# Eight f32 products in place of f16 triples in the last part of a minGRU and expert kernel, and seven products of zeros between its waits

## The chip, the cores and the metric

The kernel runs as one program on the 8 cores of one Trainium2 chip. Two cores share a sequence of 1024 tokens: each writes 512 of them, and the second core of a pair recomputes what it needs of the first half. The time is the device time in microseconds (us) of the slowest core. PE is TensorE, DVE VectorE, ACT ScalarE, POOL GpSimd, SP the engine that issues most transfers.

## The reference, cut to what matters

All of it is float32. For each sequence `b`, six rows `sa, ca, ga, sb, cb, gb` come from `silu(c) @ wmod`; both gates are kept at 0.25 or more in magnitude.

```python
h = layernorm(x) * (1 + ca) + sa
x_in = silu(h @ W1 + b1);  skip = silu(h @ W2 + b2)
z = sigmoid(x_in @ Wz + bz);  ht = x_in @ Wh + bh
s[t] = (1 - z[t]) * s[t-1] + z[t] * ht[t]          # scan over the tokens
x = x + ga * ((skip + s) @ Wo + bo)                # "output" and first residual
h = layernorm(x) * (1 + cb) + sb
xa = layernorm(h, ln_g, ln_b) @ attn_w + attn_b + h      # "attention"
y = gelu(xa @ w1[e] + b1[e]) @ w2[e] + b2[e]       # expert e, fixed per 256 tokens
x = x + gb * gelu(y @ next_w + next_b)
```

## The kernel before

A matrix product with f16 operands is made of three: every float32 operand `v` is split into `hi` (v rounded to f16) and `lo` (v - hi in f16), the weights after multiplication by 64 (`WSCALE`), and PE adds `w_hi v_hi + w_lo v_hi + w_hi v_lo` into one PSUM bank. The result is 64 times too large and is scaled by 1/64 where it is read. ACT or DVE makes `hi`, DVE or POOL makes `lo`.

Each core's 512 own tokens go through the back half in three parts (`PARTS`): part 0 has tokens 0 to 255 (two tiles of 128), part 1 has 256 to 383, part 2, the last (`LAST`), 384 to 511. The scan runs over 512 channels in four blocks `j`, so an output product of a tile is four blocks deep.

The order on every engine is written out by hand, one list per engine, and an engine takes its list strictly in order; semaphores (`s_...`) tie the lists together. What follows on each part, with the lines that matter:

- `summed(p, j)` (DVE, L639): `s32 = hs / 64 + skip`, written to `s32`, which lies in the tile `wh_raw`. Then `mixed_high` (ACT, L447) makes `s_hi` and `mixed_low` (POOL L324 or DVE L731) makes `s_lo`.
- `output_block(p, j)` (PE, L1036 and L1040): the three products with `wo`. For parts 0 and 1 the residual `xg` is added on DVE by `residual1` (L647). For the last part PE puts `64 * xg` into the bank first (`residual_start`, L1049, an f32 product with `ident64`), and DVE reads the statistics straight from the bank.
- `stats2`, `moments2`, `variance2` (DVE, L559, L564, L570), `rsqrt` (POOL, L312), `centred2` (DVE, L669), `modulated2` (DVE, L676) give `h2`, and the same three with `rsqrt` once more the second normalisation's `rstd`.
- `turn_h2(p)` (PE, L1054) transposes `h2` into a bank; `turned2_high` (ACT, L451) and `turned2_low` (DVE, L700) make `h2T_hi` and `h2T_lo`; `attention(p)` (PE, L1064) multiplies them by the split `wa`. `attended(p)` (DVE, L693) makes `xa`.
- `attention_turn(p)` (PE, L1074) transposes `xa`; `attended_high` (ACT, L455) and `attended_low` (DVE, L700) split it; `expand_high`, `expand_low` (PE, L1086, L1087, L1094) are the expert's first product, `contract_high`, `contract_low` (L1104, L1109) its second, `next_high`, `next_low` (L1128, L1133) the last one.

PE's list of the tail is: output of part 1, `turn_h2(0)`, `next_bias_product` (L1140), `residual_start`, output blocks 0 and 1 of part 2, `attention(0)`, output blocks 2 and 3, `attention_turn(0)`, `turn_h2(1)`, expansion of part 0, `attention(1)`, `turn_h2(2)`, and on through the expert. DVE's list around it is: `summed(2, 2)`, `summed(2, 3)`, `stats2(1)`, `turned2_low(0)`, `moments2(1)`, `mixed_low(2, 2)`, `variance2(1)`, `centred2(1)`, `next_bias_column`, `attended(0)`.

`keep_busy(psum, count)` (L928) issues `count` products of zeros (512 columns, f16) into a bank that nobody reads then; the kernel calls it 15 times' worth at the start of the program, none later.

Of the kernel before, what the change touches and what calls it, by code (L numbers as in the profile page):

```python
# [48 lines left out]
HIGH_ON_DVE = ((0, 0), (0, 1), (0, 2), (1, 0), (1, 1), (1, 2), (1, 3), (2, 0), (2, 1), (2, 2))  # L49

# [27 lines left out]
def build_program():  # L78
# [12 lines left out]
    with ExitStack() as ctx:  # L91
        def sb(name, shape, dt=F32):
            return ctx.enter_context(nc.sbuf_tensor(name, shape, dt))
# [24 lines left out]
        w_hi = {n: sb(f"{n}_hi", [P, b, c], F16) for n, (b, c) in WEIGHTS.items()}  # L118
        w_lo = {n: sb(f"{n}_lo", [P, b, c], F16) for n, (b, c) in WEIGHTS.items()}

        ident, ident64 = sb("ident", [P, P]), sb("ident64", [P, P])
# [38 lines left out]
        h2T_hi, h2T_lo = sb("h2T_hi", [P, N], F16), sb("h2T_lo", [P, N], F16)  # L160
# [11 lines left out]
        s_w_hi = {n: sem(f"s_hi_{n}") for n in WEIGHTS}  # L172
        s_w_lo = {n: sem(f"s_lo_{n}") for n in WEIGHTS}
# [24 lines left out]
        s_s_lo = [[sem(f"s_s_lo_{p}_{j}") for j in range(J)] for p in range(len(PARTS))]  # L198
        s_o_psum, s_x1, s_last_x1, s_u2 = sem("s_o_psum"), sem("s_x1"), sem("s_last_x1"), sem("s_u2")
        s_h2, s_xa = sem("s_h2"), sem("s_xa")  # L200
        s_h2T_psum, s_h2T_hi, s_h2T_lo = sem("s_h2T_psum"), sem("s_h2T_hi"), sem("s_h2T_lo")
# [99 lines left out]
        def _(pool):  # L301
# [62 lines left out]
            pool.wait_ge(s_ident, 1)  # L364
            nc.gpsimd.tensor_scalar(ident64[:], ident[:], WSCALE, 1.0, ALU.mult, ALU.mult)
# [11 lines left out]
            for j in range(2):  # L377
                mixed_low(2, j)
            mixed_low(2, 3)
# [13 lines left out]
        def _(act):  # L393
# [45 lines left out]
            def last_residual1():  # L439

                act.wait_ge(s_u2, PT)
                nc.scalar.activation(x1[:, part_tiles(LAST)], by_tile(out_bank[LAST], LAST), ACT.Copy, scale=UNSCALE
                                     ).then_inc(s_last_x1, 1)
# [5 lines left out]
            def turned2_high(p):  # L449
                act.wait_ge(s_h2T_psum, p + 1)  # L450
                nc.scalar.activation(h2T_hi[:, part_cols(p)], turn_bank[p][:, 0:width(p)], ACT.Copy).then_inc(s_h2T_hi, 1)  # L451
# [45 lines left out]
            act.wait_ge(s_wa_ready, 2)  # L497
            split_hi("wa")
# [19 lines left out]
            for j in range(2):  # L518
                mixed_high(2, j)
            turned2_high(0)  # L520
            for j in range(2, 4):
                mixed_high(2, j)
            attended_high(0)
            turned2_high(1)
            last_residual1()
            expanded(0, range(2))
            turned2_high(2)
# [17 lines left out]
        def _(dve):  # L545
# [116 lines left out]
            def variance2(p):  # L662
                variance(2, PARTS[p], EPS * WSCALE * WSCALE if p == LAST else EPS)
# [21 lines left out]
            def variance3(p):  # L685
                variance(3, PARTS[p], EPS, WSCALE * WSCALE)
# [16 lines left out]

            def turned2_low(p):
                psum_low(turn_bank[p], 1.0, h2T_hi, h2T_lo, s_h2T_hi, p, s_h2T_lo)
# [106 lines left out]
            for n in ("up0", "dn0", "wn", "up1", "dn1", "wa"):  # L812
                split_lo(n)
# [55 lines left out]
            turned2_low(0)  # L869
            moments2(1)  # L870
            mixed_low(2, 2)
# [13 lines left out]
            turned2_low(1)  # L885
# [7 lines left out]
            turned2_low(2)  # L893
# [22 lines left out]
        def _(pe):  # L916
# [109 lines left out]
            def output_block(p, j):  # L1026
# [4 lines left out]
                pe.wait_ge(s_s_hi[j], p + 1)  # L1031
                psum = [out_bank[p][:, tile_cols(i - PARTS[p].start)] for i in PARTS[p]]
                at = [tile_cols(i) for i in PARTS[p]]
                for k, w in enumerate((w_hi, w_lo)):
                    for i in range(len(PARTS[p])):
                        nc.tensor.matmul(psum[i], s_hi[:, j, at[i]], w["wo"][:, j], start=(j, k, i) == (0, 0, 0) and p < LAST,  # L1036
                                         stop=False)
                pe.wait_ge(s_s_lo[p][j], 1)
                for i in range(len(PARTS[p])):
                    mm = nc.tensor.matmul(psum[i], s_lo[:, j, at[i]], w_hi["wo"][:, j], start=False,  # L1040
                                          stop=j == J - 1 and i == len(PARTS[p]) - 1)
# [3 lines left out]
            def residual_start():  # L1045

                pe.wait_ge(s_xg, PT)
                pe.wait_ge(s_b, J * (LAST + 1) + 3)
                nc.tensor.matmul(out_bank[LAST][:, 0:D], ident64[:], xg[:, PT - 1], start=True, stop=False)  # L1049
# [7 lines left out]
            def attention(p):  # L1057

                pe.wait_ge(s_h2T_lo, p + 1)
                psum = [turn_bank[p][:, tile_cols(i - PARTS[p].start)] for i in PARTS[p]]  # L1060
                passes = ((h2T_hi, w_hi), (h2T_hi, w_lo), (h2T_lo, w_hi))
                for k, (v, w) in enumerate(passes):
                    for i in range(len(PARTS[p])):
                        mm = nc.tensor.matmul(psum[i], v[:, tile_cols(PARTS[p].start + i)], w["wa"][:, 0],  # L1064
                                              start=k == 0 and i == 0, stop=k == 2 and i == len(PARTS[p]) - 1)
                mm.then_inc(s_attn_psum, 1)
# [135 lines left out]
            residual_start()  # L1202
            for j in range(2):
                output_block(2, j)
            attention(0)
            for j in range(2, 4):
                output_block(2, j)
            attention_turn(0)
            turn_h2(1)
            expand_high(0, 0)  # L1210
# [106 lines left out]
```

## Time and profile before

| | us |
|---|---|
| median of 2 runs (86.89 and 88.25) | 87.57 |
| the profiled execution | 87.11 |
| its span, on the slowest core (core 4) | 85.6 |
| spans of the 8 cores | 83.0 to 85.6 |
| PE, DVE, ACT, POOL busy on that core | 75.6, 67.6, 45.9, 32.2 |

The span goes from the first to the last instruction of a core; the profiled execution's own time is 1.5 us longer than the span of its slowest core. In all views times are counted from the start of the core's span. Where a view gives a TensorE clock, 1.00 (or 9 in the row of digits) is 2.4 GHz and 0.50 is 1.2 GHz. Matmuls are pipelined: a duration of 0.22 us includes the drain, and the distance between the starts of two neighbours is what one costs in a dense stretch.

### The profile page before, as it was taken

How to read it: one execution, taken by the hardware profiler on the slowest of the kernel's cores; microseconds unless marked ns; L12 is line 12 of the kernel's file. 1: busy time of each engine (PE TensorE's matmuls, PEld its weight loads, DVE VectorE, ACT ScalarE, POOL GpSimd, SP SyncE). 2: the span in 40 equal slices, each digit the busy share in tenths (PEclk: the TensorE clock that was granted, in tenths of full speed). 3: DMA queues.
4: the chain of work that ended last, by engine and by line, in shares of the span. 5: the costliest groups of instructions: out<-in, count | busy, mean ns of one | idle time of the engine just before them, and what ended most of it. 6: DMA issues, size and time to landing. Idle time of an engine off the chain costs nothing.

```text
span 85.6 us, 2151 instructions; the slowest of 8 cores (83.0 to 85.6 us)
## 1 busy us (share of the span) xinstructions
PE 75.6 (88%) x612; PEld 50.5 (59%) x612; DVE 67.6 (79%) x188; ACT 45.9 (54%) x107; POOL 32.2 (38%) x53
## 2 busy tenths in 40 slices
PE   1969986769999999999999999999999946999950
PEld 0326432534444454444468898999999833788820
DVE  2283369599999998999999328988999999779950
ACT  0602531597999931797004731384297624469840
POOL 4054069929019980000000000444257655456500
PEclk9999999999999999999999999999999999589999
DMA  0969999989300000000000000000000000000012
GB/s 2 180 129 246 249 278 419 252 251 288 115 4 0 0 0 0 0 0 0 0 8 0 0 0 0 4 8 4 0 8 0 0 0 4 0 0 8 4 61 61
DMA packets 3467, 5.52 MB, mean 65 GB/s; under 512 B 512, under 2 KB 1792, under 8 KB 3456
## 3 DMA queue, kind: packets, MB, share of 16 engines
q1 hardware_dynamic: 3024, 5.06, 21.3%
q10 hardware_dynamic: 432, 0.33, 1.6%
q8 instruction: 5, 0.08, 0.4%
q14 instruction: 6, 0.05, 0.2%
HBM read 5.13 MB, written 0.26 MB: 63 GB/s over the span
## 4 chain that ended last, share of the span: by engine, by line
PE 62%; DVE 12%; DMA 9%; issue 8%; ACT 2%; SPq 1%; POOL 1%; DVEq 0%; ACTq 0%
PE bank L919 14%; PE bank L923 14%; PE bank L920 14%; DMA x_all<-x 9%; PE bank L1104 2%; PE bank L956 2%; DVE hs L631 2%; DVE bb L613 2%; PE bank L1086 2%; DVE stats L559 2%; PE bank L1087 2%; PE bank L1094 2%; PE bank L1109 1%; POOL rstd L312 1%; PE bank L947 1%
## 5 line engine op out<-in xcount | busy, mean ns | idle before, releaser
L324 POOL TENSOR_TENSOR s_lo<-wh_raw,s_hi 128x128 f16<-128x128 f32 (+1 forms) x10 | 6.1, 606 | 27.7 <-ACT s_hi L447 27.7
L920 PE MATMUL bank<-xin_hi,wh_lo 128*128 128x128 f16 (+2 forms) x64 | 16.0, 273 | 0.0
L919 PE MATMUL bank<-xin_hi,wh_hi 128*128 128x128 f16 (+2 forms) x64 | 16.0, 273 | 0.0
L923 PE MATMUL bank<-xin_lo,wh_hi 128*128 128x128 f16 (+2 forms) x64 | 15.9, 273 | 0.0
L920 PE MATMUL bank<-xin_hi,wz_lo 128*128 128x128 f16 (+2 forms) x64 | 15.9, 273 | 0.0
L919 PE MATMUL bank<-xin_hi,wz_hi 128*128 128x128 f16 (+2 forms) x64 | 15.9, 273 | 0.0
L923 PE MATMUL bank<-xin_lo,wz_hi 128*128 128x128 f16 (+2 forms) x64 | 15.9, 273 | 0.0
L434 ACT ACTIVATE z<-bank,cols_sb 128x128 f32<-128x128 f32 (+2 forms) x16 | 7.6, 473 | 8.4 <-PE bank L923 8.3
L312 POOL TENSOR_TENSOR rstd<-var_eps,minus_half 128x2 f32<-128x2 f32 (+1 forms) x10 | 7.2, 720 | 10.9 <-DVE var_eps L570 10.9
L613 DVE SCALAR_TENSOR_TENSOR bb<-bank,bh,z 128x128 f32<-128x128 f32 (+2 forms) x16 | 7.4, 464 | 3.4 <-PE bank L923 3.4
L928 PE MATMUL bank<-zeros 128*128 128x512 f16 x15 | 6.9, 628 | 1.9 <-DVE zeros L771 1.9
L447 ACT ACTIVATE s_hi<-wh_raw 128x128 f16<-128x128 f32 (+1 forms) x12 | 4.1, 345 | 7.9 <-DVE wh_raw L639 7.9
L318 POOL TENSOR_TENSOR xin_lo<-hs,xin_hi 128x512 f16<-128x512 f32 x4 | 6.4, 1631 | 4.2 <-ACT xin_hi L418 4.2
L436 ACT ACTIVATE a<-bank,minus_bz 128x128 f32<-128x128 f32 (+2 forms) x16 | 7.6, 474 | 0.0
L919 PEld LDWEIGHTS bank<-xin_hi,wz_hi 128*128 128x128 f16 x64 | 6.3, 98 | 2.2
L923 PEld LDWEIGHTS bank<-xin_lo,wh_hi 128*128 128x128 f16 x64 | 6.3, 98 | 2.1
L919 PEld LDWEIGHTS bank<-xin_hi,wh_hi 128*128 128x128 f16 x64 | 6.3, 98 | 2.1
L923 PEld LDWEIGHTS bank<-xin_lo,wz_hi 128*128 128x128 f16 x64 | 6.3, 98 | 2.1
L920 PEld LDWEIGHTS bank<-xin_hi,wh_lo 128*128 128x128 f16 x64 | 6.3, 98 | 2.1
L920 PEld LDWEIGHTS bank<-xin_hi,wz_lo 128*128 128x128 f16 x64 | 6.3, 98 | 2.1
L551 DVE SCALAR_TENSOR_TENSOR wh_lo<-wh_raw,wh_hi 128x512 f16<-128x512 f32 x4 | 6.3, 1642 | 0.0
L631 DVE TENSOR_TENSOR_SCAN hs<-a,bb 128x512 f32<-128x512 f32 x4 | 4.9, 1226 | 0.7 <-DVE bb L613 0.5
(155 smaller groups left out, 175.2 us busy)
## 6 DMA issues: line engine op xcount, KB each, us to landing
wz_raw<-wz SPq DMA_DIRECT2D x2, 512.0 KB, 9.2
wh_raw<-wh SPq DMA_DIRECT2D x2, 512.0 KB, 11.5
w_raw<-w SPq DMA_DIRECT2D x2, 256.0 KB, 6.6
up_raw<-up SPq DMA_DIRECT2D x2, 256.0 KB, 11.7
dn_raw<-dn SPq DMA_DIRECT2D x2, 256.0 KB, 11.6
x_all<-x SPq DMA_DIRECT2D x1, 256.0 KB, 7.5
wmod_sb<-wmod SPq DMA_DIRECT2D x1, 256.0 KB, 7.9
wo_raw<-wo SPq DMA_DIRECT2D x1, 256.0 KB, 12.1
```

Of the source, the lines that this page charges most:

```text
L312: nc.gpsimd.tensor_tensor(rstd[n][:, at], var_eps[n][:, at], minus_half[:, 0:len(tiles)], ALU.pow).then_inc(s_rstd[n], 1)
L318: nc.gpsimd.tensor_tensor(xin_lo[:, j, N:], xin_plane(1, j), xin_hi[:, j, N:], ALU.subtract).then_inc(s_xin_lo1, 1)
L324: nc.gpsimd.tensor_tensor(s_lo[:, j, at], s32[:, j, at], s_hi[:, j, at], ALU.subtract).then_inc(s_s_lo[p][j], 1)
L434: nc.scalar.activation(z[:, j, at], gate_bank(grp, j), ACT.Sigmoid, scale=UNSCALE, bias=cols[:, C_BZ + j:C_BZ + j + 1]).then_inc(s_z, 1)
L436: nc.scalar.activation(a[:, j, at], gate_bank(grp, j), ACT.Sigmoid, scale=-UNSCALE, bias=minus_bz[:, j:j + 1]).then_inc(s_a, 1)
L551: nc.vector.scalar_tensor_tensor(out=w_lo[n][:, at], in0=(source or raw[n])[:, at], scalar=WSCALE, in1=w_hi[n][:, at], op0=ALU.mult, op1=A ...
L613: nc.vector.scalar_tensor_tensor(out=bb[:, j, at], in0=hidden_bank(grp, j), scalar=bh64[:, j:j + 1], in1=z[:, j, at], op0=ALU.add, op1=ALU ...
L631: nc.vector.tensor_tensor_scan(hs[:, j, GROUPS[grp]], a[:, j, at], bb[:, j, at], state, ALU.mult, ALU.add).then_inc(s_scan, 1)
L919: nc.tensor.matmul(psum, w_hi[n][:, block, w_cols], v_hi, start=first, stop=False)
L920: nc.tensor.matmul(psum, w_lo[n][:, block, w_cols], v_hi, start=False, stop=False)
L923: return nc.tensor.matmul(psum, w_hi[n][:, block, w_cols], v_lo, start=False, stop=final)
L928: nc.tensor.matmul(psum[:], zeros[:, 0:P], zeros[:], start=True, stop=True)
```

## The change

The last part's output product and all of attention take their float32 operands as they are. So:

- `output_block(2, j)` is one f32 product of `s32` and `wo_gated`; it waits for `summed`. `mixed_high` and `mixed_low` of part 2 go (ACT four, POOL three, DVE one). `residual_start` uses `ident` instead of `ident64`, and what reads that bank does without the factor 64.
- `attention(p)` is one f32 product per tile with `raw["wa"]`; ACT copies the turned `h2` as f32 (`turned2`), and DVE's three `turned2_low` go. The factor 64 leaves `variance3`.
- The split of `wa` (ACT and DVE) and `ident64` (POOL) go.
- PE gets seven products of zeros into `bank[0]`: one behind `attention(0)`, four behind the last output block, one behind `attention_turn(0)`, one behind `turn_h2(1)`; and a wait for `s_x1` ahead of output part 2, since `bank[0]` held part 0's output.

```diff
...
@@ -361,8 +362,6 @@
             rsqrt(1, 3, X_SETS[3])
             split_hi("wz", range(J))
             split_hi("wh", range(J))
-            pool.wait_ge(s_ident, 1)
-            nc.gpsimd.tensor_scalar(ident64[:], ident[:], WSCALE, 1.0, ALU.mult, ALU.mult)
             own_low()
             for j in range(2):
                 mixed_low(0, j)
@@ -374,9 +373,6 @@
             biased(0)
             mixed_low(1, 3)
             rsqrt(3, 0, PARTS[0])
-            for j in range(2):
-                mixed_low(2, j)
-            mixed_low(2, 3)
             rsqrt(2, 1, PARTS[1])
             biased(1)
             rsqrt(2, 2, PARTS[2])
@@ -439,16 +435,16 @@
             def last_residual1():
 
                 act.wait_ge(s_u2, PT)
-                nc.scalar.activation(x1[:, part_tiles(LAST)], by_tile(out_bank[LAST], LAST), ACT.Copy, scale=UNSCALE
+                nc.scalar.activation(x1[:, part_tiles(LAST)], by_tile(out_bank[LAST], LAST), ACT.Copy
                                      ).then_inc(s_last_x1, 1)
 
             def mixed_high(p, j):
                 act.wait_ge(s_sum, J * p + j + 1)
                 nc.scalar.activation(s_hi[:, j, part_cols(p)], s32[:, j, part_cols(p)], ACT.Copy).then_inc(s_s_hi[j], 1)
 
-            def turned2_high(p):
+            def turned2(p):
                 act.wait_ge(s_h2T_psum, p + 1)
-                nc.scalar.activation(h2T_hi[:, part_cols(p)], turn_bank[p][:, 0:width(p)], ACT.Copy).then_inc(s_h2T_hi, 1)
+                nc.scalar.activation(h2T[:, part_cols(p)], turn_bank[p][:, 0:width(p)], ACT.Copy).then_inc(s_h2T, 1)
 
             def attended_high(p):
                 act.wait_ge(s_xa_psum, p + 1)
@@ -494,8 +490,6 @@
             load_table(ACT.Sigmoid)
             for n in ("up0", "dn0", "wn", "up1", "dn1"):
                 split_hi(n)
-            act.wait_ge(s_wa_ready, 2)
-            split_hi("wa")
             act.wait_ge(s_wo_gated, 1)
             nc.scalar.activation(w_hi["wo"][:], wo_gated[:], ACT.Copy, scale=WSCALE).then_inc(s_w_hi["wo"], 1)
             gate_planes(0)
@@ -515,16 +509,12 @@
             mixed_high(1, 3)
             gate_planes(3, (3,))
             load_table(ACT.Gelu)
-            for j in range(2):
-                mixed_high(2, j)
-            turned2_high(0)
-            for j in range(2, 4):
-                mixed_high(2, j)
+            turned2(0)
             attended_high(0)
-            turned2_high(1)
+            turned2(1)
             last_residual1()
             expanded(0, range(2))
-            turned2_high(2)
+            turned2(2)
             expanded(0, (2,))
             attended_high(1)
             expanded(0, (3,))
@@ -660,7 +650,7 @@
                 moments(2, PARTS[p])
 
             def variance2(p):
-                variance(2, PARTS[p], EPS * WSCALE * WSCALE if p == LAST else EPS)
+                variance(2, PARTS[p])
 
             def centred2(p):
 
@@ -683,7 +673,7 @@
                 moments(3, PARTS[p])
 
             def variance3(p):
-                variance(3, PARTS[p], EPS, WSCALE * WSCALE)
+                variance(3, PARTS[p])
 
             def attended(p):
 
@@ -700,9 +690,6 @@
                 nc.vector.scalar_tensor_tensor(out=lo[:, part_cols(p)], in0=psum[:, 0:width(p)], scalar=scale,
                                                in1=hi[:, part_cols(p)], op0=ALU.mult, op1=ALU.subtract
                                                ).then_inc(s_lo_made, 1)
-
-            def turned2_low(p):
-                psum_low(turn_bank[p], 1.0, h2T_hi, h2T_lo, s_h2T_hi, p, s_h2T_lo)
 
             def attended_low(p):
                 psum_low(attend_bank[p], 1.0, xa_hi, xa_lo, s_xa_hi, p, s_xa_lo)
@@ -809,7 +796,7 @@
             gate_rows()
             gate_residual1()
             attention_bias()
-            for n in ("up0", "dn0", "wn", "up1", "dn1", "wa"):
+            for n in ("up0", "dn0", "wn", "up1", "dn1"):
                 split_lo(n)
             split_lo("wo", wo_gated)
             dve.wait_ge(s_bias, 2)
@@ -866,9 +853,7 @@
             for j in range(2, 4):
                 summed(2, j)
             stats2(1)
-            turned2_low(0)
             moments2(1)
-            mixed_low(2, 2)
             variance2(1)
             centred2(1)
             next_bias_column()
@@ -882,7 +867,6 @@
             moments3(1)
             attended_low(0)
             variance3(1)
-            turned2_low(1)
             modulated2(2)
             stats3(2)
             attended(1)
@@ -890,7 +874,6 @@
             up_high(0, 0)
             variance3(2)
             up_high(0, 1)
-            turned2_low(2)
             up_low(0, 1)
             attended_low(1)
             attended(2)
@@ -1028,15 +1011,20 @@
                     if p == 0:
                         pe.wait_ge(s_w_lo["wo"], 1)
                         pe.wait_ge(s_b, J)
-                pe.wait_ge(s_s_hi[j], p + 1)
+                if p < LAST:
+                    pe.wait_ge(s_s_hi[j], p + 1)
+                else:
+                    pe.wait_ge(s_sum, J * p + j + 1)
                 psum = [out_bank[p][:, tile_cols(i - PARTS[p].start)] for i in PARTS[p]]
                 at = [tile_cols(i) for i in PARTS[p]]
-                for k, w in enumerate((w_hi, w_lo)):
+                if p == LAST:
+                    mm = nc.tensor.matmul(psum[0], s32[:, j, at[0]], wo_gated[:, j], start=False, stop=j == J - 1)
+                for k, w in enumerate((w_hi, w_lo) if p < LAST else ()):
                     for i in range(len(PARTS[p])):
-                        nc.tensor.matmul(psum[i], s_hi[:, j, at[i]], w["wo"][:, j], start=(j, k, i) == (0, 0, 0) and p < LAST,
-                                         stop=False)
-                pe.wait_ge(s_s_lo[p][j], 1)
-                for i in range(len(PARTS[p])):
+                        nc.tensor.matmul(psum[i], s_hi[:, j, at[i]], w["wo"][:, j], start=(j, k, i) == (0, 0, 0), stop=False)
+                if p < LAST:
+                    pe.wait_ge(s_s_lo[p][j], 1)
+                for i in range(len(PARTS[p]) if p < LAST else 0):
                     mm = nc.tensor.matmul(psum[i], s_lo[:, j, at[i]], w_hi["wo"][:, j], start=False,
                                           stop=j == J - 1 and i == len(PARTS[p]) - 1)
                 if j == J - 1:
@@ -1046,7 +1034,7 @@
 
                 pe.wait_ge(s_xg, PT)
                 pe.wait_ge(s_b, J * (LAST + 1) + 3)
-                nc.tensor.matmul(out_bank[LAST][:, 0:D], ident64[:], xg[:, PT - 1], start=True, stop=False)
+                nc.tensor.matmul(out_bank[LAST][:, 0:D], ident[:], xg[:, PT - 1], start=True, stop=False)
 
             def turn_h2(p):
                 for i in PARTS[p]:
@@ -1056,13 +1044,11 @@
 
             def attention(p):
 
-                pe.wait_ge(s_h2T_lo, p + 1)
-                psum = [turn_bank[p][:, tile_cols(i - PARTS[p].start)] for i in PARTS[p]]
-                passes = ((h2T_hi, w_hi), (h2T_hi, w_lo), (h2T_lo, w_hi))
-                for k, (v, w) in enumerate(passes):
-                    for i in range(len(PARTS[p])):
-                        mm = nc.tensor.matmul(psum[i], v[:, tile_cols(PARTS[p].start + i)], w["wa"][:, 0],
-                                              start=k == 0 and i == 0, stop=k == 2 and i == len(PARTS[p]) - 1)
+                pe.wait_ge(s_wa_ready, 2)
+                pe.wait_ge(s_h2T, p + 1)
+                for i in range(len(PARTS[p])):
+                    mm = nc.tensor.matmul(turn_bank[p][:, tile_cols(i)], h2T[:, tile_cols(PARTS[p].start + i)], raw["wa"][:, 0],
+                                          start=i == 0, stop=i == len(PARTS[p]) - 1)
                 mm.then_inc(s_attn_psum, 1)
 
             def attention_turn(p):
@@ -1200,13 +1186,18 @@
             turn_h2(0)
             next_bias_product()
             residual_start()
+            pe.wait_ge(s_x1, 1)
             for j in range(2):
                 output_block(2, j)
             attention(0)
+            keep_busy(bank[0], 1)
             for j in range(2, 4):
                 output_block(2, j)
+            keep_busy(bank[0], 4)
             attention_turn(0)
+            keep_busy(bank[0], 1)
             turn_h2(1)
+            keep_busy(bank[0], 1)
             expand_high(0, 0)
             expand_low(0, 0)
             attention(1)
```

## Rows read from the trace of the kernel before

**Rows 1.** The page, part 2: TensorE clock granted in each of 40 equal slices, in tenths

```profile
PEclk9999999999999999999999999999999999589999
```

**Rows 2.** The list of cores: span of each core and its mean granted TensorE clock

```profile
core 0: 83.0 us, clock 0.991
core 1: 84.5 us, clock 0.998
core 2: 84.8 us, clock 0.977
core 3: 85.1 us, clock 0.977
core 4: 85.6 us, clock 0.980
core 5: 83.7 us, clock 0.979
core 6: 83.7 us, clock 0.991
core 7: 85.4 us, clock 0.980
```

**Rows 3.** Busy time by stretch (stretch, length, PE busy, clock): cores 1, 2, 3, 4, 7

```profile
...
72.30:75.70 3.40, 3.28 (x31) 1.00 0.00 0
...
72.30:75.70 3.40, 3.40 (x29) 0.72 0.00 0
...
72.30:75.70 3.40, 3.40 (x25) 0.69 0.00 0
...
72.30:75.70 3.40, 3.40 (x18) 0.50 0.00 0
...
72.30:75.70 3.40, 3.40 (x20) 0.56 0.00 0
```

**Rows 4.** Timeline of PE on core 1 (start, duration, instruction)

```profile
67.69 0.46 PE L1049 MATMUL bank<-xg,ident 128*128 128x128 f32 x2
```

**Rows 5.** Timeline of PE on core 4, with idle time before and its releaser

```profile
67.56 0.46 PE L1049 MATMUL bank<-xg,ident 128*128 128x128 f32 x2
67.86 0.22 PE L1036 MATMUL bank<-wo_hi,s_hi 128*128 128x128 f16 x1
67.92 0.22 PE L1036 MATMUL bank<-wo_lo,s_hi 128*128 128x128 f16 x1
...
69.90 0.27 PE L1064 MATMUL bank<-wa_hi,h2T_hi 128*128 128x128 f16 x2 [0.68 <-DVE h2T_lo L700]
...
71.01 0.56 PE L1074 MATMUL bank<-ident,xa 128*128 128x128 f32 x2 [0.28 <-DVE xa L693]
...
72.30 0.37 PE L1086 MATMUL bank<-xa_hi,up_hi 128*128 128x256 f16 x1 [0.27 <-ACT xa_hi L455]
```

**Rows 6.** Busy time by stretch on core 4, PE alone (columns as in rows 3)

```profile
67.86:72.30 4.44, 2.49 (x24) 1.00 0.01 2
20.00:67.00 47.00, 47.00 (x435) 1.00 0.05 15
```

**Rows 7.** Timeline of DVE on core 4

```profile
69.14 0.29 DVE L559 BATCH_NORM_STATS2 stats<-x 128x6 f32<-128x128 f32 x1
69.34 0.41 DVE L700 SCALAR_TENSOR_TENSOR h2T_lo<-bank,h2T_hi 128x256 f16<-128x256 f32 x1
69.67 0.18 DVE L564 BATCH_NORM_AGGREGATE mean_var<-stats 128x2 f32<-128x6 f32 x1
69.75 0.27 DVE L731 TENSOR_TENSOR s_lo<-wh_raw,s_hi 128x128 f16<-128x128 f32 x1
69.95 0.15 DVE L570 TENSOR_SCALAR var_eps<-mean_var 128x1 f32<-128x1 f32 x1
...
70.51 0.61 DVE L693 SCALAR_TENSOR_TENSOR xa<-bank,rstd,h_biased 128x128 f32<-128x128 f32 x2
```

**Rows 8.** Timeline of PE on core 4, four products of 512 columns

```profile
18.69 1.03 PE L951 MATMUL bank<-xm_hi,w_lo 128*128 128x512 f16 x4
```

More of the change, by code:

```diff
@@ L49 @@
 HIGH_ON_DVE = ((0, 0), (0, 1), (0, 2), (1, 0), (1, 1), (1, 2), (1, 3), (2, 0), (2, 1), (2, 2))
+WHOLE = ("wa",)
 GROUPS = (slice(0, N),) + tuple(slice(N + r.start * P, N + r.stop * P) for r in PARTS)
@@ L117, in build_program @@
         raw = {n: sb(f"{n}_raw", [P, b, c]) for n, (b, c) in WEIGHTS.items()}
-        w_hi = {n: sb(f"{n}_hi", [P, b, c], F16) for n, (b, c) in WEIGHTS.items()}
-        w_lo = {n: sb(f"{n}_lo", [P, b, c], F16) for n, (b, c) in WEIGHTS.items()}
-        ident, ident64 = sb("ident", [P, P]), sb("ident64", [P, P])
+        w_hi = {n: sb(f"{n}_hi", [P, b, c], F16) for n, (b, c) in WEIGHTS.items() if n not in WHOLE}
+        w_lo = {n: sb(f"{n}_lo", [P, b, c], F16) for n, (b, c) in WEIGHTS.items() if n not in WHOLE}
+        ident = sb("ident", [P, P])
         ones = sb("ones", [P, P])
@@ L159, in build_program @@
         ab_part, h2_biased = sb("ab_part", [P, D]), sb("h2_biased", [P, PT, D])
-        h2T_hi, h2T_lo = sb("h2T_hi", [P, N], F16), sb("h2T_lo", [P, N], F16)
+        h2T = sb("h2T", [P, N])
         xa_hi, xa_lo = sb("xa_hi", [P, N], F16), sb("xa_lo", [P, N], F16)
@@ L171, in build_program @@
         s_raw = {n: [sem(f"s_raw_{n}_{k}") for k in range(2 if n in ("wz", "wh") else 1)] for n in WEIGHTS}
-        s_w_hi = {n: sem(f"s_hi_{n}") for n in WEIGHTS}
-        s_w_lo = {n: sem(f"s_lo_{n}") for n in WEIGHTS}
+        s_w_hi = {n: sem(f"s_hi_{n}") for n in WEIGHTS if n not in WHOLE}
+        s_w_lo = {n: sem(f"s_lo_{n}") for n in WEIGHTS if n not in WHOLE}
         s_stored, s_last_stored = sem("s_stored"), sem("s_last_stored")
@@ L197, in build_program @@
         s_s_hi = [sem(f"s_s_hi_{j}") for j in range(J)]
-        s_s_lo = [[sem(f"s_s_lo_{p}_{j}") for j in range(J)] for p in range(len(PARTS))]
+        s_s_lo = [[sem(f"s_s_lo_{p}_{j}") for j in range(J)] for p in range(LAST)]
         s_o_psum, s_x1, s_last_x1, s_u2 = sem("s_o_psum"), sem("s_x1"), sem("s_last_x1"), sem("s_u2")
         s_h2, s_xa = sem("s_h2"), sem("s_xa")
-        s_h2T_psum, s_h2T_hi, s_h2T_lo = sem("s_h2T_psum"), sem("s_h2T_hi"), sem("s_h2T_lo")
+        s_h2T_psum, s_h2T = sem("s_h2T_psum"), sem("s_h2T")
         s_attn_psum = sem("s_attn_psum")
```

## The prediction

> **What bounds the kernel now.** I read the page first. In its row of granted clocks PE has the full clock nearly everywhere (nines) and about half of it for a slice and a half near the end [rows 1]. So there are two questions: what holds PE in front of that place, and what the low clock costs.
>
> The list of cores comes next, since the time is that of the slowest core. The spans run from 83.0 to 85.6 us; the longest are those of cores 4, 7, 3, 2 and 1, in this order [rows 2]. The mean clock in that list does not say who lost it at the end, so I took the stretch from 72.3 to 75.7 us of these five [rows 3]: core 4 was granted 0.50 in all of it (1.2 GHz), core 7 0.56, core 3 0.69 and core 2 0.72, while core 1 had 1.00 (2.4 GHz). The four slowest cores are those whose clock fell; core 1 (84.5), which kept it, comes next, and cores 0, 5 and 6 end at 83.7 or before.
>
> What that fall costs is read from two cores that were level before it. The product that starts the last residual (L1049) begins at 67.56 us on core 4 and at 67.69 on core 1 [rows 4, 5]. From there core 4 needs 85.6 - 67.56 = 18.0 us to its end, core 1 84.5 - 67.69 = 16.8 us. Core 4 was ahead by 0.13 and ends 1.1 behind: the fall costs 1.2 us on a core that has it whole.
>
> What PE did before it fell: on core 4 it was busy for the whole 47 us from 20 to 67 [rows 6]. Then come long holes: the first attention products start at 69.90 after 0.68 us of idle for DVE's `h2T_lo`, the turn of `xa` at 71.01 waits for DVE's `xa`, the expansion at 72.30 waits for ACT's `xa_hi` [rows 5]. From 67.86 to 72.30 PE is busy for 2.49 of 4.44 us, drains included [rows 6]; its 18 f16 products, at 0.06 each, and its three transposes are less than 2 us of streaming. The clock went down at the end of this stretch. Core 1 has the same holes and kept its clock, so it is a matter of where the holes fall, core by core.
>
> What holds PE in these holes is DVE, which works without a break there: stats, `h2T_lo`, moments, `s_lo`, variance, and `xa` at 70.51 [rows 7]. Once PE has the expansion, the work is dense and PE sets the end on every core.
>
> **The change part by part.**
>
> *The splits that go.* For the last part, ACT's four `s_hi`, POOL's three `s_lo` and DVE's one disappear; for attention, DVE's three `h2T_lo`. Far earlier, the f16 pair of `wa` (one ACT and one DVE instruction) and POOL's `ident64` go. PE is busy without a gap from 20 to 67 us [rows 6], so nothing early can reach the end; if that cover were gone, each is one instruction, of the size of the `h2T_lo` row (0.41 us) or less. What counts is DVE between the statistics of part 1 and `xa`. Taken out are `h2T_lo` (69.34 to the next start at 69.67, 0.33 us) and `s_lo` (69.75 to 69.95, 0.20 us) [rows 7]: 0.53 us of DVE. But both lie where DVE would wait for itself. Moments follow their statistics: stats start at 69.14 and last 0.29, so they end at 69.43. Variance started 0.10 after the end of moments (69.67 + 0.18 = 69.85, then 69.95), so 0.10 is what a result takes to be seen. Without the two: moments at 69.53, over at 69.71, variance at 69.81 instead of 69.95. So `xa` moves up by 0.14 us, not by 0.53. Bounds: 0 and 0.53; I take 0.14, since both rows that it rests on are on this very spot. The `h2T_lo` of parts 1 and 2 lie behind the expansion, where PE sets the pace: nothing taken.
>
> *f32 products.* The last output is four f32 products in place of twelve f16 ones, attention four in place of twelve. The nearest row of an f32 product of 128 columns is L1049: from 67.56 to the next start at 67.86, 0.30 us; an f16 one takes 0.06 (67.86 to 67.92) [rows 5]. So 0.30 replaces 0.17, 0.13 more each. Six of the eight (four outputs, two attention products of part 0) fall into the holes: outputs 0 and 1 from 67.86 to 68.46, attention 0 to 69.06, and outputs 2 and 3 can start when DVE's sums are there, a little before stats at 69.14, and end at about 69.8. PE then is ready 1 us before `xa`, so they cost nothing; without the hole they would cost 0.8. The other two (attention of parts 1 and 2) lie in dense PE work, the first of them in front of a transpose that waits for DVE. I take 0.13 for the two together; bounds 0 and 0.26. By the Trainium skill, "FP8 and Floating Point Precision", section TensorE Precision Notes, a true f32 product is four passes through the array; at the f16 step of 0.056 that would be 0.22 us instead of the row's 0.30, and the term 0.05 instead of 0.13. I stay with the row.
>
> *Seven products of zeros.* Each has 512 columns. Four with 512 columns take 1.03 us together with the drain of the last [rows 8], so at most 0.26 each and nearer 0.21 as a step. One stands behind attention 0 (69.06 to 69.3, the sums of outputs 2 and 3 are then ready, so it may push these by 0.1 to 0.2). Four stand behind output 3 and in front of the turn of `xa`: from about 69.9 to 70.75. PE turned `xa` at 71.01, and would now at 70.87. So they end 0.1 us before the wait does. The next is behind that turn, in front of the turn of `h2` part 1, the last in front of the expansion, which waits for ACT until 72.16; the two need 0.43 of the 1.3 us between, and the two turns 0.4. Cost: 0 as long as every block ends before its wait. If one is caught by its wait it costs up to 0.26; two such, 0.5, is my upper bound. Queued behind them on PE are the turn, ACT's `xa_hi` and then the whole expansion, so what is late here is late at the end.
>
> What they do: six f32 products at 0.30 (1.8 us), seven of zeros at 0.21 (1.5) and the transposes fill nearly 3.7 of the 4.4 us from 67.86 to 72.3, against less than 2 before. The longest hole left is about 0.3 us. I expect that the clock stays at its upper level on all cores. No row of the tail shows that zeros count as work, but the stretch before the holes shows that dense work keeps it.
>
> *The exact scalings* (1/64 left out of `x1`, epsilon and rstd of the last part) have the same instructions: nothing.
>
> **The sum.** With the clock held, core 4 ends at 85.6 - 1.2 = 84.4, core 7 likewise near 84.3, and core 1 with 84.5 becomes the slowest. Core 1: 84.5 - 0.14 + 0.13 + 0 = 84.5. The span goes from 85.6 to 84.5, 1.1 us less. The profiled execution took 87.11 us, 1.5 outside its span, so it would take 86.0. It stands 0.46 below the median of the two runs shown (87.57); counted from that median it would be 86.5. I predict by the execution that I could read: **86.0 us**.
>
> **The rivals.**
>
> 1. *The clock holds and DVE gives back more.* If the f16 reads and waits around the two DVE instructions don't hide, `xa` comes 0.53 earlier, not 0.14, and if a shorter DVE queue lets the dense part run tighter too, some tenths more go. 86.0 - 0.4 - 0.3 = 85.3. For it: DVE is without a gap until the end of the tail. Against: the 0.10 between result and reader, and PE without a gap on core 1.
>
> 2. *The change does not do what it says: the clock still falls.* Either zeros don't count, or 0.3 us holes are enough. The gain of 1.2 is gone, the 0.14 stays, and the f32 products of parts 1 and 2 cost twice 0.13 at half clock: 87.11 - 0.14 + 0.26 to 0.5 = 87.3. For it: core 1 with the same holes as core 4 shows that no single hole decides. Against: PE never fell while it was dense.
>
> 3. *Zeros hold PE's queue: slower than before.* The place is the block of four in front of the turn of `xa`. It ends at 70.75 against 70.87. It decides if it ends later: by more than 0.1 us, each tenth more is a tenth at the end. At half clock the four need 4 x 0.43 = 1.7 and end near 71.6, 0.75 late, and the single ones up to 0.43 late once more. With the fall not removed: 87.1 - 0.1 + 0.75 + 0.43 = 88.2. It takes a core whose clock is already down at 69.9, which no row shows: it is 1.00 on core 4 up to there and beyond.
>
> **How the numbers follow.** Clock held, as summed: 0.68, 85.4 to 86.7. Rival 1: 0.14. Rival 2: 0.13. Rival 3: 0.05. The range of 8 in 10 runs from rival 1 to rival 2, 85.2 to 87.2. Some 2% is about what a measurement of this kernel can tell from no change; 2% below 87.57 is 85.8. So rival 1 and a part of the likeliest case (somewhat over a third of it) lie beyond: faster 0.33, within 2% 0.62, slower 0.05.
>
> **What would show it.** The granted clock from 70 to 77 us is 1.00 on all cores; no `s_lo` of the last part, no `h2T_lo`; from L1049's start to the end of the core 16.8 us on every core, instead of 18.0 on some; `xa` begins about 1.2 us after the stats of part 1, not 1.4; the turn of `xa` still waits for DVE and not behind zeros; an f32 product steps by 0.2 to 0.3 us. I am wrong if a core still shows 0.5 there, if the expansion starts later than before counted from L1049 (4.7 us), or if the cores' starts, which this change doesn't touch, spread more than the fall was worth.

## The result, and the profile after

| | before | after |
|---|---|---|
| median | 87.72 us (86.89 to 88.43, 10 runs) | 86.39 us (86.07 to 87.82, 11 runs) |
| the profiled execution | 87.11 us | 85.98 us |
| its span, slowest core | 85.6 us | 84.4 us |

The ratio of after to before is 0.9847, with a 95% interval of 0.9811 to 0.9884: 1.5% faster in these runs, a gain beyond its interval and inside the 2% that was called the same. Medians are those of all executions, ratios those of the fast ones alone, without executions in which one die ran at a lower clock or that took over 1.5% more than the fastest of their kernel. Each ratio below was measured against new executions of the kernel before, so ratios of different runs do not compare closely: three kernels that need the same time in the tail, with medians of 86.39, 86.4 and 86.43 us, come out at 0.9847, 0.9895 and 0.9943. The sign of the gain is sure in all three; its size is known less well than one interval says, 0.6 to 1.5%. The span lost 85.6 - 84.4 = 1.2 us, the profiled execution's time 1.13 us.

The first view is the page's row of granted clocks, which answers to [rows 1]:

```profile
PEclk9999999999999999999999999999999999999999
```

It has no low slice left. The page is that of one core, so the next view is the busy time by stretch (stretch, length, PE busy and products, clock, DMA share, GB/s), here of cores 1, 4 and 7 for the holes and the stretch behind them, as in [rows 3] and [rows 6]:

```profile
67.50:72.30 4.80, 4.66 (x28) 1.00 0.00 0
72.30:75.70 3.40, 3.23 (x31) 1.00 0.01 2
...
67.50:72.30 4.80, 4.66 (x28) 1.00 0.00 0
72.30:75.70 3.40, 3.23 (x29) 1.00 0.01 2
...
67.50:72.30 4.80, 4.49 (x26) 1.00 0.01 2
72.30:75.70 3.40, 3.40 (x35) 1.00 0.02 5
```

All eight cores have 1.00 in both stretches. In the first of them PE is busy for 4.5 to 4.7 of 4.8 us; in the same stretch core 4 had 2.85 before.

What that is worth shows best from the start of the product that opens the last residual (L1049 before, L1037 after) to the end of the core:

| us from that product to the end | cores that kept the clock | cores whose clock fell |
|---|---|---|
| before | 16.8 to 17.0 (cores 0, 1, 5, 6) | 17.7 to 18.0 (2, 3, 4, 7) |
| after | 16.9 to 17.2 (all eight) | none |

So in these two executions the change removed the fall, which four cores had before, and left the others as fast as they were within 0.2 us. PE's timeline on core 4 shows the new order of the stretch in [rows 5]:

```profile
67.49 0.46 PE L1037 MATMUL bank<-xg,ident 128*128 128x128 f32 x2
67.78 0.62 PE L1021 MATMUL bank<-wo_raw,wh_raw 128*128 128x128 f32 x4
68.24 0.61 PE L1050 MATMUL bank<-wa_raw,h2T 128*128 128x128 f32 x4
68.69 0.38 PE L911 MATMUL bank<-zeros 128*128 128x512 f16 x1
69.10 0.68 PE L1021 MATMUL bank<-wo_raw,wh_raw 128*128 128x128 f32 x4
69.62 1.03 PE L911 MATMUL bank<-zeros 128*128 128x512 f16 x4
70.69 0.56 PE L1060 MATMUL bank<-ident,xa 128*128 128x128 f32 x2
71.09 0.38 PE L911 MATMUL bank<-zeros 128*128 128x512 f16 x1
71.41 0.30 PE L1042 MATMUL bank<-ident,h 128*128 128x128 f32 x1
71.55 0.38 PE L911 MATMUL bank<-zeros 128*128 128x512 f16 x1
71.98 0.27 PE L1072 MATMUL bank<-xa_hi,up_hi 128*128 128x256 f16 x1
...
72.75 0.38 PE L1080 MATMUL bank<-xa_lo,up_hi 128*128 128x256 f16 x2 [0.17 <-DVE xa_lo L690]
73.28 0.27 PE L1042 MATMUL bank<-ident,h 128*128 128x128 f32 x1
```

An f32 product counts as two records. Every block of zeros is through before its wait ends: a product of zeros steps by 0.215 us (eight of them, further down, take 1.89 us with the drain where four take 1.03), so the four are issued by 69.62 + 4 x 0.215 = 70.48, and the turn of `xa` starts at 70.69. Counted from the first row, the turn of `xa` comes 3.20 us later (before, on core 4: 71.01 - 67.56 = 3.45) and the expansion 4.49 us later (before: 4.74). So 0.25 us is gained up to there. The next row takes it back: the expansion's low product (L1080) starts 5.26 us after the first row, exactly as on core 1 before (72.95 - 67.69 = 5.26), and waits for DVE's `xa_lo`. The row of core 1 before:

```profile
72.95 0.38 PE L1094 MATMUL bank<-xa_lo,up_hi 128*128 128x256 f16 x2
```

Why DVE is no earlier there stands in its timeline on core 4, the first three rows against [rows 7]:

```profile
69.06 0.29 DVE L549 BATCH_NORM_STATS2 stats<-x 128x6 f32<-128x128 f32 x1
69.46 0.18 DVE L554 BATCH_NORM_AGGREGATE mean_var<-stats 128x2 f32<-128x6 f32 x1
69.75 0.15 DVE L560 TENSOR_SCALAR var_eps<-mean_var 128x1 f32<-128x1 f32 x1
...
70.21 0.60 DVE L683 SCALAR_TENSOR_TENSOR xa<-bank,rstd,h_biased 128x128 f32<-128x128 f32 x2
...
71.58 0.14 DVE L560 TENSOR_SCALAR var_eps<-mean_var 128x1 f32<-128x1 f32 x1
71.86 0.35 DVE L659 SCALAR_TENSOR_TENSOR u<-bank,mean_var,mod_rows 128x128 f32<-128x128 f32 x1
72.12 0.17 DVE L554 BATCH_NORM_AGGREGATE mean_var<-stats 128x2 f32<-128x6 f32 x1
72.21 0.39 DVE L690 SCALAR_TENSOR_TENSOR xa_lo<-bank,xa_hi 128x256 f16<-128x256 f32 x1
```

The last part's `u` starts 0.28 us after the variance in front of it. Before, that step was 0.06 us on the same core:

```profile
71.89 0.14 DVE L570 TENSOR_SCALAR var_eps<-mean_var 128x1 f32<-128x1 f32 x1
71.95 0.34 DVE L669 SCALAR_TENSOR_TENSOR u<-bank,mean_var,mod_rows 128x128 f32<-128x128 f32 x1
```

The profile names nothing that it waits for, and the step is 0.28 or 0.29 on all eight cores now. These 0.22 us are nearly all of the 0.25 us that had been gained in front of them. ACT has the like further on: its first `g` starts 0.28 to 0.33 us late on all cores, and the profile names no releaser ("issue" is its word for that):

```profile
79.46 0.47 ACT L472 ACTIVATE g<-bank,next_bias 128x256 f32<-128x256 f32 x1 [0.32 <-issue]
```

### The profile page after: what moved, and what is told of

It is laid out like the page before. It is cut to its first block, busy times and chain, and to the rows that moved or that the text cites. A ratio compares the mean times of both kernels' runs of the same rounds, so it can differ in the third digit from the quotient of the medians.

```text
span 84.4 us, 2120 instructions; the slowest of 8 cores (83.4 to 84.4 us)
## 1 busy us (share of the span) xinstructions
PE 74.4 (88%) x611; PEld 48.8 (58%) x611; DVE 67.0 (79%) x183; ACT 44.6 (53%) x102; POOL 29.9 (35%) x49
## 4 chain that ended last, share of the span: by engine, by line
PE 55%; DVE 16%; issue 11%; DMA 8%; ACT 3%; SPq 1%; POOL 1%; DVEq 1%; ACTq 0%
PE bank L902 15%; PE bank L906 15%; PE bank L903 15%; DMA x_all<-x 8%; PE bank L939 2%; DVE stats L549 2%; DVE hs L621 2%; DVE bb L603 2%; DVE xm_lo L587 2%; DVE wh_raw L629 1%; PE bank L1090 1%; POOL rstd L313 1%; DVE mean_var L554 1%; DVE result L724 1%; PE bank L1080 1%
## 5 line engine op out<-in xcount | busy, mean ns | idle before, releaser
L325 POOL TENSOR_TENSOR s_lo<-wh_raw,s_hi 128x256 f16<-128x256 f32 (+1 forms) x7 | 4.1, 592 | 26.7 <-ACT s_hi L443 26.7
L911 PE MATMUL bank<-zeros 128*128 128x512 f16 x22 | 7.6, 468 | 1.9 <-DVE zeros L758 1.9
L319 POOL TENSOR_TENSOR xin_lo<-hs,xin_hi 128x512 f16<-128x512 f32 x4 | 5.9, 1510 | 2.8 <-ACT xin_hi L414 2.8
L443 ACT ACTIVATE s_hi<-wh_raw 128x256 f16<-128x256 f32 (+1 forms) x8 | 2.9, 364 | 6.5 <-DVE wh_raw L629 6.5
L541 DVE SCALAR_TENSOR_TENSOR wh_lo<-wh_raw,wh_hi 128x512 f16<-128x512 f32 x4 | 5.4, 1402 | 0.0
```

What stands on the lines that cost most here:

```text
L319: nc.gpsimd.tensor_tensor(xin_lo[:, j, N:], xin_plane(1, j), xin_hi[:, j, N:], ALU.subtract).then_inc(s_xin_lo1, 1)
L325: nc.gpsimd.tensor_tensor(s_lo[:, j, at], s32[:, j, at], s_hi[:, j, at], ALU.subtract).then_inc(s_s_lo[p][j], 1)
L541: nc.vector.scalar_tensor_tensor(out=w_lo[n][:, at], in0=(source or raw[n])[:, at], scalar=WSCALE, in1=w_hi[n][:, at], op0=ALU.mult, op1=A ...
L911: nc.tensor.matmul(psum[:], zeros[:, 0:P], zeros[:], start=True, stop=True)
```

## The experiments

The theory: the zeros hold the clock (A), and the f32 operands pay only by letting the outputs end before the zeros have to start. The first rival: the f32 products alone do it, with more passes on PE and a shorter hole (B). Two further questions came from the trace: is what comes late on PE in the holes late at the end, and what are the stalls with no releaser. In the tables of the runs, "to the end" is again the time from the last residual's product to the end of the core.

### The changed kernel without zeros

```diff
@@ PE's list @@
             attention(0)
-            keep_busy(bank[0], 1)
             for j in range(2, 4):
                 output_block(2, j)
-            keep_busy(bank[0], 4)
             attention_turn(0)
-            keep_busy(bank[0], 1)
             turn_h2(1)
-            keep_busy(bank[0], 1)
```

> The changed kernel without its seven products of zeros. Theory A (the zeros hold TensorE's clock): the clock from 70 to 77 us falls to 0.50 again on some of the eight cores, those need about 1.1 us more from L1037 to their end than the others, and the time is near that of the kernel before, 87.3 to 87.8 us, ratio 0.995 to 1.00. Theory B (the f32 products alone do it, by more passes and a shorter hole): the clock is 1.00 everywhere and the time stays near the changed kernel's, 86.3 us, ratio 0.985.

Measured: 87.33 us median, ratio 0.9987 (0.9946 to 1.0027). The busy time by stretch of cores 2, 3, 6 and 7:

```profile
70.00:77.00 7.00, 6.16 (x42) 0.76 0.00 1
...
70.00:77.00 7.00, 5.48 (x29) 0.76 0.00 1
...
70.00:77.00 7.00, 5.74 (x35) 0.76 0.00 1
...
70.00:77.00 7.00, 6.57 (x46) 0.76 0.00 1
```

The other four have 1.00. To the end: 16.8 to 16.9 us on the four that kept the clock, 17.9 to 18.2 on the four that did not. On core 3 PE still has holes of 0.24, 0.92, 0.16 and 0.27 us:

```profile
69.55 0.68 PE L1021 MATMUL bank<-wo_raw,wh_raw 128*128 128x128 f32 x4 [0.24 <-DVE wh_raw L629]
71.15 0.56 PE L1060 MATMUL bank<-ident,xa 128*128 128x128 f32 x2 [0.92 <-DVE xa L683]
71.87 0.30 PE L1042 MATMUL bank<-ident,h 128*128 128x128 f32 x1 [0.16 <-DVE h L666]
72.44 0.27 PE L1072 MATMUL bank<-xa_hi,up_hi 128*128 128x256 f16 x1 [0.27 <-ACT xa_hi L451]
```

Theory B falls. The f32 half of the change is worth nothing by itself: a core with its clock needs what it needed before, and as many cores lose it. The price of the fall is 1.0 to 1.4 us.

A profile is one execution, but the mean granted clock of every core is known for all of them. In this profile the four cores whose clock fell in the tail have means of 0.98, the other four 0.997 to 1.000. Over the executions that the ratios rest on, a mean of 0.98 or less stands on 50 of 80 cores of this kernel and on 144 of 240 of the kernel before, measured beside these runs. On the eight kernels with zeros, the changed one included, it is 75 of 584. And those 75 need not be falls in the tail: in the eight profiles ten cores have such a mean, and on every one of them the low clock lies between 6.8 and 14 us (0.76 in the mean of that stretch), while from 14 to 81 us it is 1.00. The zeros of the tail do nothing for that early fall, which the kernel before has too, on its core 5. A core's mean alone does not say where its clock fell.

### The kernel before with the zeros

```diff
+            pe.wait_ge(s_x1, 1)
             for j in range(2):
                 output_block(2, j)
             attention(0)
+            keep_busy(bank[0], 1)
             for j in range(2, 4):
                 output_block(2, j)
+            keep_busy(bank[0], 4)
             attention_turn(0)
+            keep_busy(bank[0], 1)
             turn_h2(1)
+            keep_busy(bank[0], 1)
```

> The kernel before with the seven products of zeros (and the wait for s_x1) in the same places of PE's list, all operands still split. Theory A: the clock holds on all or nearly all cores, though the holes in front of s_lo and h2T_lo stay (about 0.6 and 0.7 us); the four zeros now start about 0.8 us later (output block 3 ends at 70.6 in the trace of before) and end near 71.5 where the turn of xa could start at 71.0, so 0.4 to 0.5 us of the 1.1 us are given back: 86.8 us, ratio 0.992. Theory B: the clock falls on some cores as before and the zeros only delay, 88.0 us, ratio 1.005.

Measured: 86.56 us median, ratio 0.9919 (0.9881 to 0.9957), as theory A had it. The clock is 1.00 from 70 to 77 us on all cores, though two holes in front of split operands stay. PE on core 2:

```profile
68.70 0.22 PE L1040 MATMUL bank<-wo_hi,s_lo 128*128 128x128 f16 x1 [0.56 <-POOL s_lo L324]
69.58 0.27 PE L1064 MATMUL bank<-wa_hi,h2T_hi 128*128 128x128 f16 x2 [0.67 <-DVE h2T_lo L700]
...
70.47 1.03 PE L928 MATMUL bank<-zeros 128*128 128x512 f16 x4
71.33 0.38 PE L1074 MATMUL bank<-ident,xa 128*128 128x128 f32 x2
```

The block of four starts 70.47 - 67.25 = 3.22 us after the residual's product, and the turn of `xa` comes at 4.08, right behind it and 0.88 later than in the changed kernel. To the end: 17.1 to 17.5 us instead of 16.9 to 17.2. So the zeros are the gain, and with this placing of them f32 operands are what makes room. Whether fewer zeros, placed in the holes of the split kernel, would give the whole gain without f32 was not run.

### Only the block of four, and eight in its place

```diff
             attention(0)
-            keep_busy(bank[0], 1)
...
             attention_turn(0)
-            keep_busy(bank[0], 1)
             turn_h2(1)
-            keep_busy(bank[0], 1)
```

> The changed kernel with only the block of four products of zeros; the three single ones are left out. If the total work matters and four are enough: the clock is 1.00 everywhere and the time is the changed kernel's or 0.1 us less, 86.3, ratio 0.984. If all seven are needed: the clock falls on one to three cores, 86.8 to 87.4 us.

Measured: 86.4 us, ratio 0.9895 (0.9842 to 0.9948). Clock 1.00 on all cores from 70 to 77 us; to the end 16.8 to 17.1 us. Four are enough in the execution that was profiled; the three single ones beside them neither help nor cost anything that these runs show.

```diff
-            keep_busy(bank[0], 4)
+            keep_busy(bank[0], 8)
```

> The changed kernel with eight products of zeros instead of four in front of the turn of xa. The four start at 69.62 on core 4 and the turn starts at 70.69, so four more at 0.213 us push it to about 71.35: 0.65 us late. If a late turn is a late end (PE, ACT and PE in a row behind it): 86.3 + 0.6 = 86.9 us. If the delay is taken up by the slack found later (the expansion waits for DVE's xa_lo, which had 0.3 us behind its input): 86.5 to 86.7 us.

Measured: 86.77 us, ratio 0.9973 (0.9926 to 1.0021). The median is near where the first reading put it, but the trace says that this reading is wrong. Core 4, which has its residual's product at 67.48 as the changed kernel had it at 67.49:

```profile
69.61 1.89 PE L911 MATMUL bank<-zeros 128*128 128x512 f16 x8
71.33 0.38 PE L1060 MATMUL bank<-ident,xa 128*128 128x128 f32 x2
...
72.89 0.38 PE L1080 MATMUL bank<-xa_lo,up_hi 128*128 128x256 f16 x2
```

The turn is 71.33 - 70.69 = 0.64 us late, the expansion's low product only 0.14, and to the end it is 16.9 to 17.1 us on all cores. So of 0.64 us late in front, 0.1 at most reaches the end: between the turn and the low product there was 0.5 us of slack, and DVE's `xa_lo` is what comes last. What the profiled execution (86.69 us) has more than that of the changed kernel comes from before the tail: its slowest core reaches the residual's product at 68.1 us, against 67.5. That the higher median has the same source is not shown; the 12 times of this kernel spread from 86.12 to 88.38.

### The three single ones without the block

```diff
-            keep_busy(bank[0], 4)
             attention_turn(0)
```

> The changed kernel with the three single products of zeros and without the block of four; PE then idles from 2.1 to 3.2 us after the residual's product. If any 0.65 us more of work keeps the clock: 1.00 everywhere, 86.3 us, ratio 0.985. If the long hole decides: the clock falls to 0.50 on one to four cores, with 1.0 us more on those, 86.8 to 87.4 us, ratio 0.99 to 1.00.

Measured: 86.43 us, ratio 0.9943 (0.9902 to 0.9984). The clock is 1.00 on all cores and it is 16.9 to 17.2 us to the end, with a hole of 0.92 us left in front of the turn of `xa`. So the second of the two readings, that the long hole decides, was wrong. The clock held with only 3 x 0.215 = 0.65 us more of work, spread around the hole; the run without any zeros had the same hole and lost the clock on four cores. In one profiled execution each, that is no proof that it would never fall; but of all means counted above, this kernel has 8 of 80 cores at 0.98 or less, against 50 of 80 without any zeros.

### f32 operands for attention alone

The outputs of the last part are split again (`output_block`, `ident64`, `mixed_high`, `mixed_low` and the scalings as before); attention stays f32, and the seven products of zeros stay.

```diff
@@ output_block @@
-                if p == LAST:
-                    mm = nc.tensor.matmul(psum[0], s32[:, j, at[0]], wo_gated[:, j], start=False, stop=j == J - 1)
+                for k, w in enumerate((w_hi, w_lo)):
+                    for i in range(len(PARTS[p])):
+                        nc.tensor.matmul(psum[i], s_hi[:, j, at[i]], w["wo"][:, j], ...)
```

> f32 operands for attention alone, the last part's outputs split as in the kernel before, with all seven products of zeros. It parts the 0.3 us between the kernel with zeros alone (86.56) and the changed one (86.3): with split outputs output block 3 waits for s_lo of blocks 1 to 3, so the four zeros start later. In the zeros-only kernel they started 3.22 us after the residual's product and the turn of xa came at 4.08 instead of 3.20. If the early end of the outputs is what lets the zeros fit: here the block starts at about 2.6 to 2.7, the turn comes at about 3.5, and the time lies between, 86.4 to 86.5 us, ratio 0.987 to 0.989.

Measured: 86.59 us, ratio 0.9962 (0.9924 to 0.9999). On core 4 the block of four starts 2.86 us after the residual's product and the turn of `xa` comes at 3.72, between 3.20 (both f32) and 4.08 (none), 0.2 us later than expected. The expansion's low product comes at 5.42, between 5.26 and 5.63 as well. The order of the three is as the theory has it. To the end it is 17.0 to 17.1 us, inside what the changed kernel has (16.9 to 17.2), and the intervals of the three ratios overlap: it is the times within the trace that carry this, not the medians.

### `xa_lo` earlier in DVE's list

```diff
             variance2(2)
+            attended_low(0)
             centred2(2)
             moments3(1)
-            attended_low(0)
             variance3(1)
```

> The changed kernel with DVE's attended_low(0) ahead of centred2(2) and moments3(1) instead of behind them. In the changed kernel the expansion's high products start 4.49 us after L1037 and its low products 5.26 us after it, 0.17 us of that idle for DVE's xa_lo; in the kernel before these were 4.73 and 5.26, so the 0.24 us that DVE's shorter list gained was lost in this wait. If the wait for xa_lo is what holds the dense part: the low product starts at about 4.95, 0.3 us earlier, and the end moves by 0.1 to 0.3: 86.1 us, ratio 0.982. If what stands behind it (the turn of h2 of the last part, which DVE now makes later by 0.3 us) takes its place: no gain or 0.1 to 0.2 us lost.

Measured: 87.09 us, ratio 0.9992 (0.9944 to 1.004), and 17.3 to 17.5 us to the end: slower by 0.4 us than the changed kernel's tail. On core 4, with the residual's product at 67.47, the low product starts at 5.02, 0.24 earlier than 5.26, and then:

```profile
71.92 0.42 DVE L690 SCALAR_TENSOR_TENSOR xa_lo<-bank,xa_hi 128x256 f16<-128x256 f32 x1 [0.22 <-ACT xa_hi L451]
72.26 0.34 DVE L659 SCALAR_TENSOR_TENSOR u<-bank,mean_var,mod_rows 128x128 f32<-128x128 f32 x1
...
72.97 0.35 DVE L666 SCALAR_TENSOR_TENSOR h<-u,rstd,mod_rows 128x128 f32<-128x128 f32 x1
```

The last part's `h` starts at 72.97 instead of 72.58, and PE, which did not wait for it in the changed kernel, now waits 0.27 us and turns it at 6.00 instead of 5.79. Further on the contraction waits for DVE once more and starts at 9.43 instead of 8.70. Several of DVE's results are equally late; moving one ahead makes another the last.

### The stalls with no releaser

```diff
@@ ACT's list, at its start @@
             load_table(ACT.Silu)
+            for k in range(5):
+                nc.scalar.activation(act_probe[:, k:k + 1], minus_half[:, 0:1], ACT.Silu)
@@ DVE's list, at its start @@
+            for k in range(3):
+                nc.vector.memset(dve_probe[:, k:k + 1], 0.0)
             dve.wait_ge(s_x_in[0], 16)
```

> The changed kernel with five one-column activations on ACT and three one-column memsets on DVE at the start of the program, where both wait for the first transfers. They stand for the five ACT and three DVE instructions that the change takes out ahead of the tail's stalls. In the changed kernel every core shows DVE starting u of the last part (L659) 0.28 us after the variance before it, where the kernel before took 0.06, and ACT starting the first g (L472) 0.3 us late with nothing to wait for. Theory C (the stall hangs on how many instructions an engine has run before, that is on a place in its instruction stream): both stalls move to other instructions or vanish, the last-part u starts 0.06 to 0.1 us after its variance, the expansion's low product starts 5.0 us after L1037 instead of 5.26; time 86.0 to 86.3 us, ratio 0.981 to 0.985. Theory D (they belong to these instructions, by a dependency that the trace does not show): they stay where they are and the time is that of the changed kernel.

Measured: 87.49 us, ratio 0.996 (0.9906 to 1.0015). DVE on core 4:

```profile
71.68 0.17 DVE L556 BATCH_NORM_AGGREGATE mean_var<-stats 128x2 f32<-128x6 f32 x1
72.22 0.29 DVE L551 BATCH_NORM_STATS2 stats<-h 128x6 f32<-128x128 f32 x1 [0.36 <-issue]
72.43 0.13 DVE L562 TENSOR_SCALAR var_eps<-mean_var 128x1 f32<-128x1 f32 x1
72.48 0.34 DVE L661 SCALAR_TENSOR_TENSOR u<-bank,mean_var,mod_rows 128x128 f32<-128x128 f32 x1
```

DVE's stall has left `u`, which now starts 0.05 us after its variance, and stands two instructions earlier, in front of the statistics. ACT's `g` has no stall any more: it starts at 79.80, 0.31 after the activation in front of it. With attention alone in f32, where DVE has one instruction more in front of this place than the changed kernel, the stall stands one instruction earlier, at the variance (0.16 us without a releaser). So the stalls hang on how much an engine has issued before (theory C), and not on these instructions. Nothing is won by moving them: the low product came at 5.37 on core 5 rather than the expected 5.0, and to the end it is 16.9 to 17.1 us. The profiled execution got worse in front of the tail: its slowest core reaches the residual's product at 68.6 us. What the engine does in a stall, these runs do not tell. One candidate stays open: the page counts packets on two queues of the kind "instruction" (5 and 6 in the changed kernel), without their times.

## Why the prediction was right

The forecast was 86.0 us, 85.2 to 87.2, within 2%. Measured: 86.39, and 85.98 for the profiled execution, against which the sum was made. Counted from the median the forecast named 86.5. The mechanism, the fall of the clock and what holds it, was right; of the smaller terms one failed. Point by point:

- **The fall of the clock and its price** were right. 1.2 us was read from cores 4 and 1; the run without zeros gives 17.9 to 18.2 against 16.8 to 16.9 us, which is 1.0 to 1.4.
- **That the zeros hold it**, right, and shown by the two runs that have only one half of the change each. The prediction counted the f32 products as part of the work that holds the clock; without zeros they do not hold it on four of eight cores, and with split operands the zeros hold it on all.
- **f32 products in the holes cost nothing**, right: a core that kept its clock needs 16.8 to 16.9 us with them, 16.8 to 17.0 without. Their price was mis-sized where they follow each other: the four records from 67.78 to 68.24 are two products, 0.23 us each and not 0.30 (0.26 from 69.10 to 69.62). A single one between others does take 0.30 (attention of part 1, 72.98 to 73.28). By the Trainium skill ("FP8 and Floating Point Precision", TensorE Precision Notes) a true f32 product is four passes through the array. The estimate from it, 0.22 us at the f16 step of 0.056, agrees with the 0.23 us of the dense rows and not with the 0.30 of the single one.
- **Zeros are through before each wait**, right: 70.48 for the block against the turn at 70.69; 70.75 and 70.87 were predicted.
- **DVE's part, -0.14 us, failed**, and the step that failed is that it lies on the path to the end. The term itself was somewhat small: from the residual's product to `xa` it was 70.51 - 67.56 = 2.95 before and 70.21 - 67.49 = 2.72 after, 0.23 us less. Up to the variance it is what was worked out (2.39 to 2.26); the rest is `u` behind it, whose step to the next instruction went from 0.36 to 0.26 us, for a reason that no run isolates. But nothing of it arrives, since the expansion's low product starts at 5.26 us in both kernels on a core that has its clock; before DVE's `xa_lo` stands the stall of 0.22 us that the forecast could not see.
- **The +0.13 us for f32 further on** was a little too much: counted from the residual's product, the contraction starts at 6.83 us on core 4, against 6.80 on core 1 before, and the end comes about 0.1 us later than on a core that kept its clock before.
- **The sum** came out at 84.5 (84.4 measured) with some luck. The forecast has its slowest core reach the residual's product at 67.69 us and need 16.8 more. Measured were 67.49 and 16.9 (cores 2 and 4). That starting point differs by execution: in the profiles of the eight other kernels the latest core reaches it between 67.5 and 68.6 us, a spread about as large as the price of the fall.
- **"What is late here is late at the end"**, wrong for the same reason: with eight zeros the turn was 0.64 us late and the end at most 0.1. Rival 3 was priced too high by this, and rival 1 (more of DVE's saving arrives) had no ground: the low product, not the high one, sets the dense part.
- Rivals 1 and 2 did not come about: no core fell, no core has less than 16.9 us to its end. In the chances, the part of the likeliest case that makes up "faster" is 0.33 - 0.14 = 0.19 of 0.68, somewhat over a quarter and not over a third.

## What to carry to other kernels

Read the clock core by core and in stretches: it fell on four of eight cores only, and one of those sets the time. If PE has short holes in a row ahead of dense work, a few products of zeros in front of its waits can hold the clock; here they cost nothing where they were issued before the wait ended. Compare then the time from a common point to the end on cores with and without the fall. An instruction that is saved ahead of a wait is worth nothing until the result that arrives last at the next dense stretch comes earlier as well.

## What the runs showed of the hardware that was not expected

- Less than half of the zeros was enough in the execution that was profiled: with 3 x 0.215 = 0.65 us of them and a hole of 0.92 us left the clock was 1.00 on all eight cores; with none it was at 1.2 GHz for a stretch on four.
- The clock also fell early, to 0.76 in the mean from 6.8 to 14 us, on one or two cores in seven of the ten profiled kernels, the kernel before among them. The page shows one core only and can miss it.
- ACT and DVE have stalls of 0.16 to 0.36 us with no releaser, at the same instruction on every core, and they move when a few instructions are added at the start of the engine's list. In a chain of steps of 0.06 to 0.3 us that is as much as a whole step.
- An f32 product of 128 columns steps by 0.23 to 0.26 us in a row of its like and by 0.30 alone.
